# A slot table with a row for each rank, and the place of an edge computed on VectorE

## The diff under test

The slot table changes its order from bucket * 128 + rank to rank * 262 + bucket. A rank over 127 is then outside the table by itself, so the comparison on GpSimd goes. VectorE makes the place in one operation on the rank and the bucket, once the scatter that last used the buffer has landed; GpSimd copies the edge's number and scatters it. VectorE writes its one-hots of the odd columns ahead of the group's evacuation where they stood behind it. The table comes in with one DMA, is decoded once, and TensorE turns the decoded numbers where it turned the raw ones. Targets of the padding are 1 << 23 in place of 50304.

```diff
             with nc.allow_non_contiguous_dma(reason="256 numbers"):
                 for l in range(1, LAYERS):
                     sp.dma_start(m.bias_c[:, l, :], m.b_hid[l].rearrange("(c p) -> p c", p=P)).then_inc(late_s, 16)
-            sp.wait_ge(zeros_s, 2)
+            sp.wait_ge(zeros_s, 1)
             sp.dma_start(m.slot_tab.rearrange("(p n) o -> p (n o)", p=P), m.tab_a[:, :]).then_inc(empty_s, 16)
             sp.wait_ge(parts_s, 1)
             sp.dma_start(m.bo_f[0:3, :], m.bo_parts[0:1, :, :].bitcast(F32)).then_inc(bo3_s, 16)
...
         @block.gpsimd
         def _(pool):
             g = nc.gpsimd
-            g.memset(m.tgt_i[:, :], m.NROW).then_inc(pads_s, 1)
+            g.memset(m.tgt_i[:, :], PAD).then_inc(pads_s, 1)
             g.memset(m.src_i[:, :], 0).then_inc(pads_s, 1)
             g.memset(m.ident[:, :], 0.0).then_inc(const_s, 1)
             g.memset(m.ones_f[:, :], 1.0).then_inc(const_s, 1)
...
-            v.tensor_scalar(m.edge_data[:, :, 1], m.bucket_f[:, :], float(P), None, ALU.mult)
             link(v.tensor_scalar(rest[:, :], m.lo_f[:, :], 1.0, 65536.0, ALU.add, ALU.mult))
-            v.tensor_tensor(m.edge_data[:, :, 0], rest[:, :], m.src_i[:, :], ALU.add)
+            v.tensor_tensor(m.num_f[:, :], rest[:, :], m.src_i[:, :], ALU.add)
...
         link(v.tensor_scalar(m.tab_a[:, :], m.ps[:, RANK, 0:NBK], float(P), None, ALU.is_gt))
         link(v.reduce_max(m.flag_f[:, :], m.tab_a[:, :], mybir.AxisListType.X))
         v.tensor_copy(m.flag_i[:, :], m.flag_f[:, :])
-        link(v.tensor_copy(m.row_i[:, :, :], m.tab_rows[:, :, :]))
-        link(v.tensor_scalar(m.row_i[:, :, :], m.row_i[:, :, :], 16, None, ALU.logical_shift_right))
-    elif part == 1:
-        link(v.tensor_scalar(m.tab_rows[:, :, :], m.row_i[:, :, :], 1.0, None, ALU.subtract))
-        link(v.tensor_copy(m.slot_i[:, :], m.ps[:, SLOT, 0:NBK]))
+        link(v.tensor_copy(m.slot_i[:, :], m.tab_in[:, :]))
         link(v.tensor_scalar(m.slot_src[:, :], m.slot_i[:, :], 16, None, ALU.logical_shift_right))
         link(v.tensor_scalar(m.slot_lo[:, :], m.slot_src[:, :], 1.0, None, ALU.subtract))
-    else:
+    elif part == 1:
         link(v.tensor_scalar(m.slot_i[:, :], m.slot_i[:, :], 65535, None, ALU.bitwise_and))
         v.tensor_scalar(m.tab_b[:, :], m.slot_lo[:, :], 0.0, float(FAR), ALU.is_lt, ALU.mult)
         link(v.tensor_copy(m.tab_a[:, :], m.slot_i[:, :]))
         link(v.tensor_tensor(m.slot_src[:, :], m.tab_a[:, :], m.tab_b[:, :], ALU.add))
+    else:
+        for t in range(m.RT):
+            n = min(P, NBK - t * P)
+            v.tensor_copy(m.tab_rows[0:n, t, :], m.ps[0:n, SLOT, t * P:(t + 1) * P])
 
 
 def first_pass_and_buckets(nc, m):
...
         t_evacuated, p_evacuated = sem("t_evacuated"), sem("p_evacuated")
         onehot_done, ranked = sem("onehot_done"), sem("ranked")
         rank_read, place_done, counted = sem("rank_read"), sem("place_done"), sem("counted")
-        far_done = sem("far_done")
         scattered = [sem(f"scattered{e}") for e in range(4)]
         copied, issue, tables = sem("copied"), sem("issue"), sem("tables")
-        table_in, table_turned, rows_done, rows_out = (sem("table_in"), sem("table_turned"), sem("rows_done"),
-                                                       sem("rows_out"))
+        table_in, places_done, table_turned = sem("table_in"), sem("places_done"), sem("table_turned")
+        rows_done, rows_out = sem("rows_done"), sem("rows_out")
         CHANGE = EK // 4 - 1
         block = ctx.enter_context(nc.Block())
 
...
                 if turn == 0:
                     for e in range(4):
                         sp.wait_ge(scattered[e], 16 * (EK // 4))
-                    for t in range(m.RT):
-                        n = min(P, NBK - t * P)
-                        sp.dma_start(m.tab_rows[0:n, t, :],
-                                     m.slot_tab[t * P * P:(t * P + n) * P, :].rearrange("(p s) o -> p (s o)", s=P)
-                                     ).then_inc(table_in, 16)
+                    sp.dma_start(m.tab_in[:, :],
+                                 m.slot_tab.rearrange("(p n) o -> p (n o)", p=P)).then_inc(table_in, 16)
                 if turn == 3:
                     sp.wait_ge(rows_done, 1)
                     for t in range(m.RT):
...
         @block.gpsimd
         def _(pool):
             def scatter(i, e):
-
-
                 if edge := column(i, e):
                     k, b, n = edge
                     if not (isinstance(n, int) and n == 0):
                         wait(pool, scattered[b], 16 * n)
                         pool.sem_inc(issue, 1)
-                    nc.gpsimd.tensor_copy(m.edge_now[:, b, :], m.edge_data[:, bass.ds(k, 1), :]).then_inc(copied, 1)
-                    wait(pool, rank_read, k + 1)
-                    pool.sem_inc(issue, 1)
-                    nc.gpsimd.tensor_scalar(m.rank_far[:, b:b + 1], m.rank[:, b:b + 1], float(P), float(FAR),
-                                            ALU.is_ge, ALU.mult).then_inc(far_done, 1)
-                    wait(pool, far_done, k + 1)
-                    pool.sem_inc(issue, 1)
+                    nc.gpsimd.tensor_copy(m.edge_num[:, b:b + 1], m.num_f[:, bass.ds(k, 1)]).then_inc(copied, 1)
                     wait(pool, copied, k + 1)
                     pool.sem_inc(issue, 1)
-                    nc.gpsimd.tensor_scalar(m.edge_slot[:, b:b + 1], m.edge_now[:, b, 1:2], m.rank[:, b:b + 1],
-                                            m.rank_far[:, b:b + 1], ALU.add, ALU.add).then_inc(place_done, 1)
                     wait(pool, place_done, k + 1)
                     pool.sem_inc(issue, 1)
                     nc.gpsimd.indirect_dma_start(
                         out=m.slot_tab[:, :], out_offset=bass.IndirectOffsetOnAxis(ap=m.edge_slot[:, b:b + 1], axis=0),
-                        in_=m.edge_now[:, b, 0:1], in_offset=None,
+                        in_=m.edge_num[:, b:b + 1], in_offset=None,
                         bounds_check=NBK * P - 1, oob_is_err=False).then_inc(scattered[b], 16)
 
             for e in range(4):
...
                 if edge := column(i, e):
                     k, b, n = edge
                     wait(dve, ranked, k + 1)
-                    wait(dve, place_done, k - 3)
                     v.tensor_tensor_reduce(out=m.junk[:, 0:NBK], in0=m.ps[:, RANK, 0:NBK],
                                            in1=m.oh_bucket[:, b, :].bitcast(F32), scale=1.0, scalar=0.0,
                                            op0=ALU.mult, op1=ALU.add,
                                            accum_out=m.rank[:, b:b + 1]).then_inc(rank_read, 1)
+
+            def places(i, e):
+
+
+                if edge := column(i, e):
+                    k, b, n = edge
+                    wait(dve, scattered[b], 16 * n)
+                    wait(dve, rank_read, k + 1)
+                    v.tensor_scalar(m.edge_slot[:, b:b + 1], m.rank[:, b:b + 1], float(NBK),
+                                    m.bucket_f[:, bass.ds(k, 1)], ALU.mult, ALU.add).then_inc(place_done, 1)
 
             def split_weights(l):
                 v.tensor_tensor(m.w_lo[l][:, :, :], m.w_f[l][:, :, :], m.w_hi[l][:, :, :].bitcast(F32),
...
                     return
                 read_ranks(i, 2 * r)
                 onehots(i, 2 * r + 2)
+                places(i, 2 * r)
                 split_lo(i, r)
                 read_ranks(i, 2 * r + 1)
+                onehots(i, 2 * r + 3)
+                places(i, 2 * r + 1)
                 evacuate_t(i, r)
-                onehots(i, 2 * r + 3)
                 if isinstance(i, int) and i == 1:
                     split_weights(1 + r)
 
...
                     return
                 if turn == 1:
                     dve.wait_ge(counted, EK)
-                    dve.wait_ge(table_in, 16 * m.RT)
-                if turn == 2:
+                    dve.wait_ge(table_in, 16)
+                if turn == 3:
                     dve.wait_ge(table_turned, 1)
                 finish_tables(nc, m, dve, link, turn - 1, RANK, SLOT)
-                if turn == 2:
-                    v.tensor_copy(m.flag_i[:, :], m.flag_f[:, :]).then_inc(rows_done, 1)
+                v.tensor_copy(m.flag_i[:, :], m.flag_f[:, :]).then_inc(places_done if turn < 3 else rows_done, 1)
 
             steps.run_in_two(dve, step, CHANGE, between, late_step, lead=1)
 
...
                 selves(i, r)
 
             def between(turn):
-                if turn == 1:
-                    pe.wait_ge(table_in, 16 * m.RT)
+                if turn == 2:
+                    pe.wait_ge(places_done, 1)
                     for t in range(m.RT):
-                        last = nc.tensor.transpose(m.ps[:, SLOT, t * P:(t + 1) * P], m.tab_rows[:, t, :],
-                                                   m.ident[:, :])
+                        n = min(P, NBK - t * P)
+                        last = nc.tensor.transpose(m.ps[0:n, SLOT, t * P:(t + 1) * P],
```

(12 more changed lines are left out.)

## The program it belongs to

```python
h = x @ W_in + b_in
deg = maximum(segment_sum(ones, tgt), 1)[:, None]    # tgt = src, the edge's target; its source is dst
for l in range(3):
    agg = segment_sum(h[source], tgt) / deg
    h = relu(agg @ W_agg[l] + h @ W_self[l] + b_hid[l])
y = x + (h @ W_out + b_out)
out = (y - mean(y)) / sqrt(var(y) + 1e-5)            # over the 256 features
```

## The kernel as it stood

| what | before |
|---|---|
| median of 3 runs | 2784.14 us |
| the profiled execution's own time | 2786.12 us |
| its span in the trace | 2784.2 us |
| busy over the span: TensorE, VectorE, ScalarE, GpSimd | 95%, 64%, 60%, 55% |
| a scatter's time from issue to landing (50 to 650 us) | 2.2 to 3.9 us, median 2.9 us |
| first and last scatter issued behind 50 us | 51.6 and 646.9 us |

### Its profile

The page is one execution under the profiler, slowest core; times in us unless marked ns, Lnnn a source line. Parts: engine busy times, 40 slices in busy tenths (PEclk is TensorE's granted clock), DMA queues, the critical chain, the costliest instruction groups (busy, mean ns, idle before and its releaser), DMA issues. The chain is left out here.

```text
span 2784.2 us, 67248 instructions
## 1 busy us (share of the span) xinstructions
PE 2658.7 (95%) x17970; PEld 2546.9 (91%) x17970; DVE 1791.8 (64%) x5033; ACT 1661.3 (60%) x3411; POOL 1528.6 (55%) x2767
## 2 busy tenths in 40 slices
PE   8999999998989999999998999999999899999997
PEld 7888888888979999999998999999999788888886
DVE  6555555554347777777775666666666577777775
ACT  2332322222336666666665666666666588888887
POOL 4655556661025555555553666666665466676764
PEclk9999999999989999999999999999999999999998
DMA  5555555555658888888886888888888699999997
GB/s 190 191 187 186 187 186 186 187 186 193 243 199 298 295 303 294 294 298 293 297 297 215 274 269 275 268 268 272 269 270 267 211 312 316 313 312 306 319 309 235
DMA packets 293039, 714.84 MB, mean 257 GB/s; under 512 B 53315, under 2 KB 73231, under 8 KB 292991
## 3 DMA queue, kind: packets, MB, share of 16 engines
q1 hardware_dynamic: 248991, 637.19, 65.0%
q0 software_dynamic: 44000, 77.07, 10.9%
HBM read 379.57 MB, written 360.64 MB: 266 GB/s over the span
## 5 line engine op out<-in xcount | busy, mean ns | idle before, releaser
L728 POOL DMA_INDIRECT gath<-t_tab,idx x786 | 828.0, 1053 | 475.0 <-POOL inv L724 228.2
L759 DVE TENSOR_TENSOR v_buf<-ps,in_buf 128x768 f32<-128x768 f32 x393 | 376.1, 957 | 484.5 <-PE ps L936 353.3
L351 PE MATMUL ps<-w_hi,hT_hi 128*128 128x256 f32 x2358 | 679.2, 288 | 0.0
L351 PE MATMUL ps<-w_hi,hT_lo 128*128 128x256 f32 x2358 | 661.4, 280 | 0.0
L351 PE MATMUL ps<-w_lo,hT_hi 128*128 128x256 f32 x2358 | 660.8, 280 | 0.0
L383 PE MATMUL ps<-hT_hi,w_lo 128*128 128x384 f32 x1572 | 530.2, 337 | 0.0
L383 PE MATMUL ps<-hT_hi,w_hi 128*128 128x384 f32 x1572 | 529.8, 337 | 0.0
L383 PE MATMUL ps<-hT_lo,w_hi 128*128 128x384 f32 x1572 | 529.3, 337 | 0.0
L858 ACT ACTIVATE p_out<-ps,bias_c 128x384 f32<-128x384 f32 x524 | 276.2, 577 | 325.1 <-PE ps L383 325.1
L351 PEld LDWEIGHTS ps<-w_hi,hT_hi 128*128 128x128 f32 x2358 | 446.7, 189 | 2.4 <-issue 0.2
L351 PEld LDWEIGHTS ps<-w_lo,hT_hi 128*128 128x128 f32 x2358 | 447.0, 190 | 0.0
(11 more groups left out here) (135 smaller groups left out, 4860.7 us busy)
## 6 DMA issues: line engine op xcount, KB each, us to landing
t_tab<-t_out SPq DMA_DIRECT2D x393, 384.0 KB, 4.5
p_tab<-p_out SPq DMA_DIRECT2D x393, 384.0 KB, 3.8
in_buf<-p_tab SPq DMA_DIRECT2D x393, 384.0 KB, 5.1
in_buf<-in_x SPq DMA_DIRECT2D x130, 384.0 KB
x_buf<-in_x SPq DMA_DIRECT2D x130, 384.0 KB
out<-p_out SPq DMA_DIRECT2D x130, 384.0 KB
lo_rows<-lo_tab SPq DMA_DIRECT2D x131, 128.0 KB, 4.9
gath<-t_tab,idx POOLq DMA_INDIRECT x786, 6.0
```

Source lines behind the costliest of these rows:

```text
L351: last = nc.tensor.matmul(out, h[:, q, c, j * P:(j + 1) * P], w[layer][:, c, D:WIDE], start=n == 0, stop=n == 3 * C - 1)
L728: nc.gpsimd.indirect_dma_start(out=m.gath[:, HALVES * s + h, :], out_offset=None, in_=m.t_tab[self.layer - 1][:, :], in_offset=bass.Indire ...
L759: self.nc.vector.tensor_tensor(m.v_buf[:, q, :].rearrange("p (c n) -> p c n", c=C), m.ps[:, bank:bank + C, 0:GROUP], m.in_buf[:, q, :].rea ...
```

## Measured

The kernel now needs 3.7% less time.

The changed kernel takes 2680.45 us (median of 4 runs, 2677.73 to 2683.15) where the kernel before takes 2783.99 us (median of 4). The ratio is 0.9633 with a 95% interval of 0.9616 to 0.9649: 103.5 us or 3.7% faster. That is outside the range forecast (2692 to 2742 us), on the fast side.

A forecast was written before the change was run, and what follows sets the result against it. GpSimd was taken to set the pace while edges are placed, TensorE after the change. 67 us from 85 groups, with the table worth 3 us at most, became 2784 - 69 = 2715 us, range 2692 to 2742 us.

The forecast's parts named there:

- What bounds the stretch: While edges are placed, 50 to 680 us: GpSimd sets the pace, 598.5 us for 188 columns, 3.18 us each.
- Who limits after the change: Groups with columns: GpSimd falls to about 4.3 us a group, so TensorE sets the pace at 5.3 to 5.6 us.
- The size of the step in pace: About 85 of 98 groups with columns save 6.3 - 5.5 = 0.8 us each, 67 us.
- late groups plus four counts: TensorE's pace from late groups without columns, 4.8 us at 36 matmuls; four more counts make 5.3 us a group.
- The loading of the slot table: The table's one load and its turn on TensorE: worth 3 us at most either way.
- The other side named: VectorE's in-order places delay its evacuations by over 0.8 us a group: 6.5 us a group, 2800 us; slower 0.03.

## Looking back

### Why the prediction was wrong

The main cause of the 103.5 us is that GpSimd's serial chain per column of edges became shorter than TensorE's work per column. Taking GpSimd's comparison (and the operand that it made) out of the kernel before, and nothing else, gave 2680.93 us, the time of the whole change (2680.45 us, where the kernel before took 2783.99 us); putting two operations with unused results on GpSimd into the changed kernel took all of it away (2811.36 us). The pace of a group followed GpSimd's time for two columns, its busy time and the pauses between its own operations, where that was the longer one: 2 x 3.18 us and 6.36 us before, 2 x 3.32 us and 6.64 us with the two unused operations. Without the comparison GpSimd's chain needs 2.64 us a column, 5.28 us a group, and the groups take TensorE's 5.35 us, as in the changed kernel.

- **What bounds the stretch: right.** The prediction named GpSimd, from its busy time and its pauses: 598.5 us for 188 columns, nearly all of it its own operations and the waits between them, while TensorE was 93% busy. The Trainium skill, Perfetto Trace Analysis, "Optimization Strategy", says to find the gaps on the engine in question and which semaphore ends them. The trace agrees: TensorE's gaps ended mostly on VectorE's rank (36.2 us from 50 to 680 us) and VectorE's on GpSimd's place (262.6 us). The Trainium skill, Perfetto Trace Analysis, "Identifying the Most-Contended Engine", says that the engine with the highest occupancy is the one to optimize first. The measurement differs here: from 200 to 300 us GpSimd was busy for 59.85 us of 100 and TensorE's weight loads for 85.00 us, and the cure lay on GpSimd.
- **Who limits after the change: right.** TensorE was named, at 5.3 to 5.6 us a group; it is TensorE at 5.35 us, with not one gap from 50 to 700 us.
- **The size of the step in pace: the step that failed.** The prediction took 6.3 - 5.5 = 0.8 us a group; measured are 6.36 - 5.35 = 1.01 us, on the 85 groups that it had rightly counted: 85.7 us in place of 67 us. The 5.5 us came from counting matmuls between 50 and 100 us in the kernel before, as if TensorE had not yet been held there. The groups' starts show that it was: up to 88.38 us they come 5.35 us apart, and then the slow pace begins within that stretch (94.14 to 100.94 us is 6.8 us). The other estimate in the same text, late groups plus four counts, gave 5.3 us and was the good one.
- **The loading of the slot table: mis-sized as well.** The prediction put the table's one load and its turn at 3 us at most either way; the six groups around it gained 13.9 us. The prediction looked at the table's own load and turn only. What started the loss was that GpSimd was four columns behind when the columns ended: in the kernel before the last rank was read at 633.53 us and the last scatter started at 646.91 us. From the start to 88 us TensorE ran ahead, and the four columns' depth of the rank buffer let it; that time was only lent and was paid back at the table. The loss shows in two waits of TensorE in the kernel before, from 625 to 680 us (total us, times, longest us; L693 turns the table, L637 the next input), and in its stretches there (us; busy us and instructions of PE, PEld, DVE, ACT and POOL; clock; DMA share; GB/s):

```profile
PE ps L693 <- DMA tab_rows<-slot_tab: 7.9, 1, 7.9
PE ps L637 <- DMA in_buf<-in_x: 1.5, 1, 1.5
```

```profile
645.00:650.00 5.00, 0.00 (x0) 0.00 (x0) 0.00 (x0) 0.41 (x1) 1.74 (x4) 0.96 0.01 0
650.00:655.00 5.00, 1.28 (x5) 0.89 (x6) 1.64 (x5) 0.00 (x0) 0.00 (x0) 0.50 0.69 200
655.00:660.00 5.00, 5.00 (x25) 5.00 (x24) 1.65 (x2) 0.81 (x1) 0.00 (x0) 0.51 0.95 379
660.00:665.00 5.00, 5.00 (x38) 4.97 (x38) 1.44 (x3) 1.76 (x3) 0.00 (x0) 1.00 0.41 150
```

TensorE waited 7.9 us for the table and 1.5 us for its next input. Behind the first wait its granted clock was 0.50 and 0.51, the level of 1.2 GHz, up to 660 us: 25 matmuls in 5 us where the next stretch has 38, and a group of 6.94 us (656.20 to 663.14 us) where the next takes 4.78 us. In the changed kernel TensorE did not stop there and the clock stayed at 1.00. With the depth halved in the kernel before, the start took 5.7 us longer, the table's groups 6.0 us less and the total did not change (2780.69 us against 2781.99 us); the wait for the table was then 1.6 us, and the clock still fell (0.56 from 655 to 660 us). With the comparison alone removed and the old loading kept, no wait for the table was left, and the clock stayed at 1.00.

- **The other side named (VectorE's place holds back its evacuations): it did not come.** The changed kernel makes VectorE's place wait for the scatter of four columns back, but no such wait shows, as GpSimd keeps up and a scatter lands 2.8 us after its issue (median). With the two unused operations on GpSimd VectorE stood 266.5 us in that wait from 50 to 700 us, and TensorE 88.3 us for the evacuation behind it; the pace of 6.64 us a group was then GpSimd's own chain (2 x 3.32 us), which reached TensorE by this way.

The prediction's sum took off 69 us, 67 for the pace and 2 for the table. Of the 34.5 us between the prediction and the result, the pace accounts for about 19 (85.7 - 67) and the table for about 12 (13.9 - 2); the rest is no larger than the scatter of the passes that the change does not touch. Neither the place on VectorE, nor the table's new order, nor the one-hot's new position was needed for this time: the kernel before without the comparison has none of them (2680.93 us), and with the one-hot put back the changed kernel took 2680.21 us. What the place on VectorE does bring is room: GpSimd waits for VectorE for 271.7 us from 50 to 680 us, while without the comparison alone its chain of 2.64 us a column stands just under TensorE's 2.68 us.

### What to carry to other kernels

For an engine that does small serial steps, add its busy time and the pauses that end in its own results; if that sum fills the stretch, the engine sets the pace even at 60% busy, and nothing else gains until the sum falls below the next engine's. The gain ends at the next engine's pace, which is best taken from spacings of one operation per round in a stretch that is surely free, not from a count over a stretch in which the regime changes. A deeper buffer in front of a slower engine did not make up for its rate (four columns against two, with the same time): it lends time at the start and takes it back at the first point where everything must be finished. So the backlog belongs into the sum, and with it what the engine that waits loses behind the wait, here a stretch at half the clock.

### What the runs showed of the hardware

A pause stands between two operations of GpSimd when the second waits for the first's result: 0.30 us between the comparison and the place, 0.20 to 0.21 us between a copy and an operation on it, and 0.85 to 0.97 us ahead of a scatter that waits for GpSimd's own result. Removing an operation of 0.24 us took 0.5 us off a column (3.18 to 2.68 us, the last with TensorE as the limit): the pause of 0.30 us behind it went too, the place took 0.29 us in place of 0.39 us with one operand less, and a pause of 0.21 us behind the copy came to light. The Trainium skill, GPSIMD Engine Reference, "Instruction dispatch", asks for a wait on the producer's completion semaphore where a GpSimd instruction reads partitions that another of its cores wrote in the instruction before. The trace does not show which core wrote; the pauses above are what such waits took in this kernel.

The scatter's own record is 1.08 us where GpSimd's chain sets its pace, and 0.98 us in the changed kernel, where GpSimd waits for VectorE ahead of nearly each; with the two unused operations the same scatter is back at 1.08 us. No run here tells why.
